# Transformer block with gated attention and adapters: an earlier load of the next x, its statistics behind the routing, another order of score blocks and PSUM banks, and later low halves

## The chip, the cores and the metric

The kernel runs on one core of one Trainium2 chip. The metric is the time of one execution on the device in microseconds (us), the median over several runs. Lower is better.

## What is computed

Eight batches of 256 tokens of width 512 pass through a gated cross-attention and a gated feed-forward part that picks 4 of 64 low-rank adapters for each token. Cut to what matters:

```python
def xattn(q, k, v, q_norm_w, k_norm_w, w_out):     # 16 heads, 4 KV heads, head width 32
    q, k = rope(rms_norm(q, q_norm_w)), rope(rms_norm(k, k_norm_w))
    scores = where(causal, q @ k.T / sqrt(32), -1e30)
    return merge(softmax(scores) @ v) @ w_out.T

def ffn(x, A, B, W, bias):                         # A: 64 x 16 x 512, B: 64 x 512 x 16
    vecs = einsum('arh,bsh->bsar', A, x)
    routes = one_hot(top_k(norm(vecs), 4)).sum() / 4
    v = einsum('bsa,bsar->bsr', routes, vecs)
    return x @ W.T + bias + einsum('bsa,ajr,bsr->bsj', routes, B, v)

x = x + tanh(g_xattn) * xattn(layernorm(x), ctx, ctx, ...)
x = x + tanh(g_ffn) * ffn(layernorm(x), ...)
```

Products that need float32 accuracy are made from three products of a high and a low half (hi*hi, hi*lo, lo*hi), which is why so many tiles come as `_hi` and `_lo`.

## The kernel before, in words

The kernel is written by hand for each engine. `run` calls `step(i, here, before)` on every engine: once for a start (-1, "NX"), for stage 0 ("ANX"), in a hardware loop for stages 1 to 5 ("FANX"), and for stages 6 ("FAN"), 7 ("FA") and 8 ("F"). In stage i, the letters say what is worked on: A is the attention of batch i, F the feed-forward part of batch i-1, N the queries and keys of batch i+1, X the load and the statistics of x for batch i+2. No planner orders the work; each engine executes its instructions in the order in which `step` issues them, and semaphores join the engines.

TensorE's order in a stage is: four scores units, one `adapter_vecs`, four times over; base products mixed with the transposed maxima, the squared norms (`ssq`) and their transpose (`normT`); the transposed scores `scores_T` with the chosen mask (`maskT`) and its spread between them; `attend(0)` and `(1)`; the transposes of q and k; three base products; `attend(2)` and `(3)`; `chosen_sum`; `project`; `delta_high(0)`, `(1)`, `y_transposed(0)`, `delta_low(0)`, `y_transposed(1)`, `delta_low(1)`.

Its results go to six PSUM banks in turn. `_unit_order` (L47) lists the units, a unit's place modulo 6 is its bank, and `take` makes TensorE wait until the bank's last unit has been read, by the semaphore that `READ` names for it. Before the change there are 52 units: yT 0 and 1 lie in banks 0 and 1, proj 0 and 1 in banks 2 and 3, and the next stage begins again with scores 0 to 3 in banks 0 to 3, vecs 0 in bank 4 and scores 4 in bank 5.

VectorE takes the maxima of the scores (`maxima_of`), rotates the next queries and keys between them (`rotate_queries`, L829 to L841, with the semaphore `q_step`; `rotate_keys`, `k_step`), chooses adapters (`route`), multiplies `vecs` by `spread` (`choose`, L900) and sums (L905 to L909), divides by the softmax sums (`inverse_sums`, `quotient`), makes the low halves `low_keys`, `low_queries`, `quotient_lo`, `v_low`, `spread_v`, does `residual` (which ends with y_ready), `statistics` of the next x, `result` and `yT_lo` (L1082). ScalarE does the exponentials and most copies out of PSUM, among them `chosenT` (L738) and `spread` (L749). `squares`, `o_hi` and others share memory with the probabilities; q_hi and q_lo lie in `vecs`, k_hi and k_lo in `roped`.

`tile_of` (L279) gives a unit of `scores_T` its head group, key block and query tile. Units 0 to 3 are the first tile. Of the second tile, each group's diagonal block (key block 1) comes first and its full block next: diagonal, full, diagonal, full. GpSimd masks the eight diagonal blocks (L1130); attend(2) waits for all of them and for the twelve exponentials. GpSimd also adds the bias into `x_out` (L1121) once the old x_out is stored.

SyncE issues the DMAs in its own order: values, x_res, the two shift rows of the negated maxima (L368), the next x and ctx (after k_roped), 24 copies into `q_stack` and `k_stack` (after the low halves), and the two halves of the output.

## Time and profile before

| | |
|---|---|
| median of 3 runs | 487.71 us (487.17 to 487.87) |
| profiled execution | 487.68 us, its span 485.9 us |
| mean granted TensorE clock | 0.989 of full |
| TensorE busy | 436.7 us (90%) |
| VectorE busy | 388.2 us (80%) |
| ScalarE busy | 153.1 us (32%) |
| GpSimd busy | 132.1 us (27%) |

The profile is one execution. Times in its rows are us from the start of the span; a row of a timeline gives the start, the busy time of the group, the engine, the line of the kernel, the operation, what it writes from what, and how many instructions are in it. A bracket at its end gives the idle time before it and whose work ended that. Matmuls are pipelined, so a group's time holds the tail of its last product and neighbouring groups overlap. PE is TensorE, DVE VectorE, ACT ScalarE, POOL GpSimd, SPq the queue of SyncE's DMA issues. Stage 5 runs from 290.6 to 343.6, stage 6 to 395.7, stage 7 to 447.2.

### The profile page before, as it was taken

To read this page: it belongs to the slowest core of one execution; us is meant where nothing else is said; L and a number is where in the kernel's file an instruction comes from. 1 tells how busy PE (TensorE), PEld (TensorE's weight loads), DVE (VectorE), ACT (ScalarE), POOL (GpSimd) and SP (SyncE) were. 2 spreads that over 40 slices of the span, in tenths; PEclk is the share of its full clock that TensorE was granted. 3 is DMA by queue.
4 is the path that set the end of the run, shared out by engine and by line. 5 is a ranking of instruction groups with operands and counts; after the bars stand their busy time and mean duration, and the time that the engine had idled before them with its cause. 6 is when DMAs were issued, how large, how long until landed. Compare 5 with 4: busy or idle time off the path is not lost.

```text
span 485.9 us, 8506 instructions
## 1 busy us (share of the span) xinstructions
PE 436.7 (90%) x2678; PEld 332.2 (68%) x2678; DVE 388.2 (80%) x1129; ACT 153.1 (32%) x295; POOL 132.1 (27%) x128
## 2 busy tenths in 40 slices
PE   0246877999999999999999999999999999999997
PEld 0134247856796588848896679758885799568875
DVE  5979988869896989879996989698987974596062
ACT  0453531371026401370127202550227112710320
POOL 3474653050222223051404032222205111502100
PEclk9999897999999999999999999999999999999999
DMA  6875263011521053103511152105400351000001
GB/s 208 313 163 194 98 152 81 31 57 42 141 78 55 0 132 127 40 16 81 135 43 55 38 130 91 55 0 120 136 7 1 77 141 45 2 2 37 8 1 43
DMA packets 23445, 38.59 MB, mean 79 GB/s; under 512 B 4672, under 2 KB 11968, under 8 KB 23424
## 3 DMA queue, kind: packets, MB, share of 16 engines
q1 hardware_dynamic: 21888, 33.74, 25.2%
q10 hardware_dynamic: 1152, 4.19, 2.3%
q0 software_dynamic: 384, 0.39, 0.4%
q8 instruction: 11, 0.18, 0.2%
q14 instruction: 10, 0.08, 0.1%
HBM read 18.25 MB, written 4.19 MB: 46 GB/s over the span
## 4 chain that ended last, share of the span: by engine, by line
PE 48%; issue 20%; DVE 15%; POOL 8%; ACT 6%; DMA 2%; PEldq 0%; SPq 0%; PEld 0%; POOLq 0%; DVEq 0%; ACTq 0%
PE bank L416 21%; PE acc L416 13%; PE bank L442 6%; POOL probs L1130 4%; ACT probs L697 4%; POOL r_rms L1139 3%; PE bank L536 2%; PE bank L467 2%; DVE stats L801 2%; ACT spread L749 1%; DMA vecs<-in_kw 1%; PE bank L503 1%; DVE yT_lo L1082 1%; DVE roped L841 1%; DVE x_out L994 1%
## 5 line engine op out<-in xcount | busy, mean ns | idle before, releaser
L1130 POOL TENSOR_SCALAR_AFFINE_SELECT probs<-probs 128x512 f32<-128x512 f32 x64 | 53.2, 862 | 126.0 <-ACT probs L697 125.9
L869 DVE CUSTOM_DVE_ANT_0 probs<-bank,const 128x128 f32<-128x128 f32 (+1 forms) x256 | 74.1, 351 | 9.5 <-PE bank L442 8.1
L697 ACT ACTIVATE probs<-bank 128x512 f32<-128x512 f32 x96 | 50.9, 675 | 25.3 <-PE bank L503 25.3
L721 ACT ACTIVATE probs<-bank 128x512 f32<-128x512 f32 x32 | 19.1, 598 | 109.4 <-PE bank L416 109.4
L442 PE MATMUL bank<-k_stack,q_stack 96*128 96x256 f32 x256 | 42.6, 310 | 10.4 <-PEq L438 6.7
L1139 POOL TENSOR_TENSOR r_rms<-r_rms,minus_half 128x1 f32<-128x1 f32 x16 | 21.5, 1345 | 108.4 <-DVE r_rms L983 108.4
L442 PEld LDWEIGHTS bank<-k_stack,q_stack 96*128 96x128 f32 x256 | 36.9, 210 | 15.1 <-PEq L438 7.6
L416 PE MATMUL bank<-yT_hi,w_a_hi 128*128 128x256 f32 x256 | 41.6, 285 | 0.0
L416 PE MATMUL bank<-yT_hi,w_a_lo 128*128 128x256 f32 x256 | 41.1, 283 | 0.0
L416 PE MATMUL bank<-yT_lo,w_a_hi 128*128 128x256 f32 x256 | 41.0, 283 | 0.0
L787 ACT CAST yT_hi<-bank 128x512 fp32r<-128x512 f32 x16 | 9.4, 587 | 97.0 <-PE bank L427 97.0
L503 PE MATMUL bank<-q_stack,k_stack 97*128 97x512 f32 x96 | 36.3, 470 | 3.3 <-DMA q_stack<-minus_max 2.8
L900 DVE TENSOR_TENSOR vecs<-vecs,spread 128x512 f32<-128x512 f32 x32 | 20.0, 685 | 23.4 <-ACT spread L749 23.4
L416 PEld LDWEIGHTS bank<-yT_hi,w_a_hi 128*128 128x128 f32 x256 | 35.4, 191 | 0.7 <-DVE maxima L869 0.4
L416 PEld LDWEIGHTS bank<-yT_lo,w_a_hi 128*128 128x128 f32 x256 | 35.2, 191 | 0.0
L416 PEld LDWEIGHTS bank<-yT_hi,w_a_lo 128*128 128x128 f32 x256 | 35.2, 191 | 0.0
L416 PE MATMUL acc<-w_b_hi,u_hi 128*128 128x512 f32 x128 | 34.3, 390 | 0.1
L416 PE MATMUL acc<-w_b_lo,u_hi 128*128 128x512 f32 x128 | 34.3, 389 | 0.0
L416 PE MATMUL acc<-w_b_hi,u_lo 128*128 128x512 f32 x128 | 33.3, 402 | 0.0
L1121 POOL TENSOR_TENSOR x_out<-x_res,gated_bias 128x1024 f32<-128x1024 f32 x8 | 20.4, 2548 | 36.2 <-DMA out<-x_out 19.6
L503 PEld LDWEIGHTS bank<-q_stack,k_stack 97*128 97x128 f32 x96 | 18.2, 205 | 16.0 <-ACT spread L749 8.0
L416 PEld LDWEIGHTS acc<-w_b_hi,u_hi 128*128 128x128 f32 x128 | 23.9, 188 | 5.5 <-DVE u_hi L947 0.5
(129 smaller groups left out, 837.7 us busy)
## 6 DMA issues: line engine op xcount, KB each, us to landing
q_stack<-vecs SPq DMA_DIRECT2D x96, 128.0 KB, 2.4
x_next<-in_x SPq DMA_DIRECT2D x8, 512.0 KB, 3.6
x_res<-in_x SPq DMA_DIRECT2D x8, 512.0 KB, 3.5
out<-x_out SPq DMA_DIRECT2D x16, 256.0 KB, 2.0
k_stack<-roped SPq DMA_DIRECT2D x84, 32.0 KB, 1.9
probs<-in_weights ACTq DMA_DIRECT2D x3, 512.0 KB, 8.6
ctx_next<-in_ctx SPq DMA_DIRECT2D x8, 128.0 KB, 3.4
in_yT<-in_weights ACTq DMA_DIRECT2D x2, 512.0 KB, 6.7
```

The lines of the kernel that those rows point to most:

```text
L416: ins = nc.tensor.matmul(out, l, r, start=(first and k == 0), stop=(last and k == len(terms) - 1), skip_group_check=True)
L442: ins = nc.tensor.matmul(ps[:, k * SEQ:(k + 1) * SEQ], q_stack[0:SHIFT_ROW, h, t * P:(t + 1) * P], k_stack[0:SHIFT_ROW, h // GROUP, :], st ...
L467: ins = nc.tensor.matmul(ps[q * HD:(q + 1) * HD, 0:SEQ], pick[:, parity * HD:(parity + 1) * HD], squares[:, 2 * q + parity, :], start=(par ...
L503: nc.tensor.matmul(ps[:, :], k_stack[0:SHIFT_ROW + 1, g, kb * P:(kb + 1) * P], q_stack[0:SHIFT_ROW + 1, g * GROUP:(g + 1) * GROUP, t * P:( ...
L536: ins = nc.tensor.matmul(ps[g * HD:(g + 1) * HD, :], l, pr, start=(kb == 0), stop=(kb == t), skip_group_check=True)
L697: nc.scalar.activation(to, bank("st", u)[:, :], ACT.Exp).then_inc(S["exp_done"], 1)
L721: nc.scalar.activation(squares[:, 2 * v:2 * v + 2, :], ps, ACT.Square).then_inc(S["squared"], 1)
L869: dve.tensor_tensor_reduce(slot, ps[:, k * SEQ:k * SEQ + keys], mask[:, 2 * P - keys:2 * P], 1.0, LOWEST, ALU.add, ALU.max, maxima[:, t * ...
L900: dve.tensor_tensor(part, part, spread[:, 2 * v:2 * v + 2, :], ALU.mult).then_inc(S["picked"], 1)
L1121: pool.tensor_tensor(x_out[:, :, :], x_res[:, :, :], gated_bias[:, :].unsqueeze(1).broadcast_to([P, TILES, DIM]), ALU.add).then_inc(S["bia ...
L1130: pool.affine_select(out=block_, in_=block_, compare_op=ALU.is_ge, fill=0.0, base=0, pattern=[[0, GROUP], [1, P]], channel_multiplier=-1). ...
L1139: pool.tensor_tensor(r_rms[:, t:t + 1], r_rms[:, t:t + 1], minus_half[:, 0:1], ALU.pow).then_inc(S["y_rooted"], 1)
```

## The change

Six edits, in the order of the diff.

1. The unit `normT` is gone: the transposed norms go to the second half of the bank of `ssq`, which is free again when the norms have been taken. After `vsum` three empty units come, and `proj` comes ahead of `yT` in the list. The order in which TensorE works doesn't change, only the banks: with 54 units, proj 0 and 1 have banks 2 and 3, yT 0 and 1 have banks 4 and 5, and banks 0 and 1 at the start of a stage were last used by the transposed q(1) and k.
2. `tile_of` orders the second tile's blocks so that units 4 to 7 are the four diagonal blocks and 8 to 11 the full ones. GpSimd's masks wait for exponential u + 1.
3. SyncE loads the rows of x for batch i+2 when both normalizations of x_next are done (the fifth q_step), ahead of the two shift rows, and ctx when k_norm has been made (the second k_step) instead of after k_roped.
4. ScalarE's copy of `chosenT` is made by VectorE, between `route` and `choose`.
5. The two bn_stats of the next x are a function of their own (`row_statistics`) with a semaphore of their own. In stages 1 to 5 they stand on VectorE behind `route` and ahead of the copy of chosenT; the rest of `statistics` stays behind `residual`. In the start and in stage 0 they stay in place.
6. In stages 1 to 6 `low_keys` and `low_queries` stand behind `v_low` instead of among the quotients.

```diff
--- before.py
+++ after.py
@@ -48,14 +48,15 @@
     u = []
     for v in range(4):
         u += [("A", "scores", 4 * v + k) for k in range(4)] + [("F", "vecs", v)]
-    u += [("A", "maxT", 0), ("F", "ssq", 0), ("F", "normT", 0)]
+    u += [("A", "maxT", 0), ("F", "ssq", 0)]
     u += [("A", "st", n) for n in range(4)]
     u += [("F", "maskT", 0)] + [("A", "st", n) for n in range(4, 6)]
     u += [("F", "spread", v) for v in range(4)] + [("A", "st", n) for n in range(6, 12)]
     u += [("A", "pv", 0), ("A", "pv", 1), ("N", "qkT", 0), ("N", "qkT", 1), ("N", "qkT", 2)]
     u += [("A", "pv", 2), ("A", "pv", 3), ("F", "vsum", 0)]
 
-    u += [("A", "yT", 0), ("A", "yT", 1), ("A", "proj", 0), ("A", "proj", 1)]
+    u += [("-", "none", n) for n in range(3)]
+    u += [("A", "proj", 0), ("A", "proj", 1), ("A", "yT", 0), ("A", "yT", 1)]
     return u
 
 
@@ -197,7 +198,7 @@
             yT_hi_ready=2, vecs_ready=4, squared=4, ssqT_ready=1, minus_ready=1, exp_done=12, chosenT_ready=1,
             spread_ready=4, o_hi_ready=2, v_hi_ready=1, q_hi_ready=2, k_hi_ready=1,
 
-            yT_lo_ready=2, maxed=32, norms_taken=1, routed=1, stat_step=10, q_step=8, k_step=5, q_roped=2, k_roped=1, picked=4,
+            yT_lo_ready=2, maxed=32, norms_taken=1, routed=1, row_stats=2, stat_step=8, q_step=8, k_step=5, q_roped=2, k_roped=1, picked=4,
             vsum_ready=1, sums_taken=2, norm_step=4, quotient_ready=2, o_lo_ready=2, v_lo_ready=1, u_hi_ready=2, q_lo_ready=2, k_lo_ready=1,
             x1_ready=2, y_step=4, rms_ready=1, var_ready=2, y_ready=2, out_ready=2, route_step=5, sum_step=2,
 
@@ -262,8 +263,8 @@
 
 
         READ = {"yT": lambda n: ("yT_lo_ready", n + 1), "scores": lambda n: ("maxed", 2 * n + 2),
-                "vecs": lambda n: ("vecs_ready", n + 1), "ssq": lambda n: ("ssqT_ready", 1),
-                "maxT": lambda n: ("minus_ready", 1), "normT": lambda n: ("norms_taken", 1),
+                "vecs": lambda n: ("vecs_ready", n + 1), "ssq": lambda n: ("norms_taken", 1),
+                "maxT": lambda n: ("minus_ready", 1),
                 "st": lambda n: ("exp_done", n + 1), "maskT": lambda n: ("chosenT_ready", 1),
                 "spread": lambda n: ("spread_ready", n + 1),
                 "pv": lambda n: (("sums_taken", "quotient_ready")[n % 2], n // 2 + 1),
@@ -278,7 +279,7 @@
 
         def tile_of(u):
 
-            return (u, 0, 0) if u < KV else ((u - KV) // 2, 1 - (u - KV) % 2, 1)
+            return (u % KV, 1 if u // KV == 1 else 0, 1 if u >= KV else 0)
 
         def chain(eng, name, batch):
 
@@ -328,8 +329,14 @@
         @block.sync
         def _(sp):
             def load_x(n):
+                load_rows(n)
+                load_ctx(n)
+
+            def load_rows(n):
                 sp.dma_start(x_next[:, :, :], a["x"][n].rearrange("(t p) c -> p t c", p=P)
                              ).then_inc(S["x_loaded"], 16)
+
+            def load_ctx(n):
                 sp.dma_start(ctx_next[:, :, :], a["ctx"][n].rearrange("(t p) c -> p t c", p=P)
                              ).then_inc(S["ctx_loaded"], 16)
 
@@ -363,6 +370,9 @@
                         wait(sp, "y_ready", i - 1)
                     if here != "ANX":
                         load_res(i)
+                    if "X" in here and "F" in here:
+                        wait(sp, "q_step", i + 1, 5)
+                        load_rows(i + 2)
                     wait(sp, "minus_ready", i)
                     for t in range(TILES):
                         sp.dma_start(q_stack[SHIFT_ROW:SHIFT_ROW + 1, :, t * P:(t + 1) * P].bitcast(F32),
@@ -375,8 +385,8 @@
                         wait_split(sp, 7)
                         load_res(i)
                 if "X" in here and "F" in here:
-                    wait(sp, "k_roped", i + 1)
-                    load_x(i + 2)
+                    wait(sp, "k_step", i + 1, 2)
+                    load_ctx(i + 2)
                 if "N" in here:
                     wait(sp, "k_lo_ready", i + 1)
                     wait(sp, "q_lo_ready", i + 1)
@@ -472,7 +482,7 @@
 
                 def norms_transposed():
                     wait(pe, "ssqT_ready", f)
-                    ps = take("normT", 0)
+                    ps = bank("ssq", 0)[:, SEQ:]
                     for t in range(TILES):
                         ins = nc.tensor.transpose(ps[:, t * P:(t + 1) * P], ssqT[:, t * P:(t + 1) * P], ident)
                     ins.then_inc(S["normT_done"], 1)
@@ -733,10 +743,6 @@
                 if "A" in here:
                     for u in range(4):
                         exponentials(u)
-                if "F" in here:
-                    wait(act, "maskT_done", f)
-                    nc.scalar.copy(chosenT[:, :], bank("maskT", 0)[:, :].bitcast(BF16)[:, 0:SEQ]
-                                   ).then_inc(S["chosenT_ready"], 1)
                 if here == "ANX":
                     for c in (4, 5, 6):
                         wait_split(act, c)
@@ -793,16 +799,20 @@
 
         @block.vector
         def _(dve):
-            def statistics(n):
-
-                did, settle = chain(dve, "stat_step", n)
+            def row_statistics(n):
+
                 wait(dve, "x_loaded", n)
                 for t in range(TILES):
-                    did(dve.bn_stats(stats[:, t, :], x_next[:, t, :]))
+                    dve.bn_stats(stats[:, t, :], x_next[:, t, :]).then_inc(S["row_stats"], 1)
+
+            def statistics(n):
+
+                did, settle = chain(dve, "stat_step", n)
                 wait(dve, "ctx_loaded", n)
                 for t in range(TILES):
                     did(dve.bn_stats(k_stats[:, t, :], ctx_next[:, t, :]))
-                settled_wait(dve, "stat_step", n, 4)
+                settled_wait(dve, "stat_step", n, 2)
+                settled_wait(dve, "row_stats", n)
                 for t in range(TILES):
                     did(dve.bn_aggr(aggr[:, t, :], stats[:, t, :]))
                     did(dve.bn_aggr(k_aggr[:, t, :], k_stats[:, t, :]))
@@ -875,7 +885,7 @@
                 did, settle = chain(dve, "route_step", f)
                 wait(dve, "normT_done", f)
                 dve.tensor_copy(norms[:, :, 0:ADAPTERS].rearrange("p t (q a) -> p t q a", q=4),
-                                bank("normT", 0)[:, 0:TILES * P].rearrange("p (t q a) -> p t q a", t=TILES, q=4
+                                bank("ssq", 0)[:, SEQ:SEQ + TILES * P].rearrange("p (t q a) -> p t q a", t=TILES, q=4
                                                                           )[:, :, :, 0:RANK]
                                 ).then_inc(S["norms_taken"], 1)
                 settled_wait(dve, "norms_taken", f)
@@ -1004,6 +1014,7 @@
                     dve.memset(wanted[:, :, :], -1.0).then_inc(S["fills"], 1)
                     dve.memset(chosen[:, :, :], 0.0).then_inc(S["fills"], 1)
                     dve.wait_ge(S["fills"], 5)
+                    row_statistics(n)
                     statistics(n)
                     tables(dve, "q_tables", HEADS, qw_b, q_cos, q_sin)
                     dve.wait_ge(S["q_tables"], 4 * TILES)
@@ -1018,6 +1029,7 @@
                         rotate_queries(n, 0, 1, "A" in here)
                     maxima_of(i, range(8, HEADS))
                 if here == "ANX":
+                    row_statistics(n)
                     statistics(n)
                     split_lo(dve, 5)
                     split_lo(dve, 6)
@@ -1034,6 +1046,11 @@
                     split_lo(dve, 7)
                 if "F" in here:
                     route(f)
+                    if "X" in here:
+                        row_statistics(n + 1)
+                    wait(dve, "maskT_done", f)
+                    dve.tensor_copy(chosenT[:, :], bank("maskT", 0)[:, :].bitcast(BF16)[:, 0:SEQ]
+                                    ).then_inc(S["chosenT_ready"], 1)
                     choose(f, "A" in here)
                 if "A" in here:
                     inverse_sums(i, 0)
@@ -1042,15 +1059,10 @@
                     low_queries(n, 0)
                     low_queries(n, 1)
                     low_keys(n)
-                if "N" in here and "F" in here:
-                    low_keys(n)
                 if "A" in here:
                     inverse_sums(i, 1)
                     quotient_lo(i, 0)
                     quotient(i, 1)
-                if "N" in here and "F" in here:
-                    low_queries(n, 0)
-                    low_queries(n, 1)
                 if "A" in here:
                     quotient_lo(i, 1)
                 if "F" in here:
@@ -1060,6 +1072,10 @@
                     spread_v(0, u_hi, v_hi, "u_hi_ready")
                     spread_v(1, u_hi, v_hi, "u_hi_ready")
                     v_low(f)
+                    if "N" in here:
+                        low_keys(n)
+                        low_queries(n, 0)
+                        low_queries(n, 1)
                     if "A" not in here:
                         spread_low(f, 0)
                         spread_low(f, 1)
@@ -1086,6 +1102,7 @@
                 if "F" in here:
                     result(f, 1)
                 if here == "ANX":
+                    row_statistics(n + 1)
                     statistics(n + 1)
 
             run(dve, step)
@@ -1126,7 +1143,7 @@
 
                         t, g = u // KV, u % KV
                         block_ = (probs1[:, g, 1, :] if t else probs0[:, g, :]).rearrange("p (n q) -> p n q", n=GROUP)
-                        settled_wait(pool, "exp_done", i, 5 + 2 * g if t else g + 1)
+                        settled_wait(pool, "exp_done", i, u + 1)
                         pool.affine_select(out=block_, in_=block_, compare_op=ALU.is_ge, fill=0.0, base=0,
                                            pattern=[[0, GROUP], [1, P]], channel_multiplier=-1
                                            ).then_inc(S["masked"], 1)
```

## Rows read from the trace of the kernel before

**Rows 1.** Table of engines by stretch, stage 5: busy us (instructions) per engine, granted clock, DMA.

```profile
290.60:343.60 53.00, 52.31 (x333) 40.32 (x333) 46.70 (x141) 17.36 (x35) 13.21 (x12) 1.00 0.27 72
```

**Rows 2.** Timeline of TensorE, end of stage 4: start us, us, instruction.

```profile
287.57 2.09 PE L416 MATMUL acc<-w_b_hi,u_lo 128*128 128x512 f32 x8
...
290.07 1.58 PE L442 MATMUL bank<-k_stack,q_stack 96*128 96x256 f32 x8 [0.41 <-DVE yT_lo L1082]
...
291.49 0.64 PE L416 MATMUL bank<-yT_hi,w_a_hi 128*128 128x256 f32 x4
```

**Rows 3.** Timeline of TensorE, end of stage 6.

```profile
393.64 2.10 PE L416 MATMUL acc<-w_b_hi,u_lo 128*128 128x512 f32 x8
...
396.54 0.64 PE L416 MATMUL bank<-yT_hi,w_a_hi 128*128 128x256 f32 x4
```

**Rows 4.** Timeline of TensorE, stage 5.

```profile
310.85 1.10 PE L503 MATMUL bank<-q_stack,k_stack 97*128 97x512 f32 x4
...
320.03 0.94 PE L416 MATMUL acc<-w_w_lo,yT_hi 128*128 128x512 f32 x3
...
321.05 1.92 PE L536 MATMUL bank<-probs,ones 128*32 128x512 f32 x16
...
340.18 0.60 PE L427 MATMUL bank<-const,scratch 128*128 128x128 f32 x4
```

**Rows 5.** Timeline of GpSimd, same stage.

```profile
317.19 3.62 POOL L1130 TENSOR_SCALAR_AFFINE_SELECT probs<-probs 128x512 f32<-128x512 f32 x3 [2.17 <-ACT probs L697]
```

**Rows 6.** Timeline of ScalarE, same stage.

```profile
313.21 0.40 ACT L738 COPY chosenT<-bank 128x256 bf16<-128x256 bf16 x1
...
314.43 2.12 ACT L749 CAST spread<-bank 128x512 bf16<-128x512 f32 x4
...
316.33 3.18 ACT L697 ACTIVATE probs<-bank 128x512 f32<-128x512 f32 x6
```

**Rows 7.** Timeline of all engines, end of stage 0.

```profile
75.53 0.59 ACT L787 CAST yT_hi<-bank 128x512 fp32r<-128x512 f32 x1 [2.72 <-PE bank L427]
...
78.34 1.05 PE L416 MATMUL bank<-yT_hi,w_a_hi 128*128 128x256 f32 x4
...
79.44 0.29 DVE L869 CUSTOM_DVE_ANT_0 probs<-bank,const 128x128 f32<-128x128 f32 x1
```

**Rows 8.** Timeline of VectorE, stage 5, and the line L801 (ns min/median/max).

```profile
315.21 2.50 DVE L900 TENSOR_TENSOR vecs<-vecs,spread 128x512 f32<-128x512 f32 x4 [3.04 <-ACT spread L749]
...
338.67 0.55 DVE L988 TENSOR_SCALAR scratch<-x_res,r_aggr,r_rms 128x512 f32<-128x512 f32 x1 [0.44 <-POOL r_rms L1139]
...
L801 DVE BATCH_NORM_STATS2 stats<-x_next x16: 674/680/694, 4.4 to 339.7; 128x6 f32<-128x512 f32 x16
```

**Rows 9.** Timeline of TensorE, stage 7.

```profile
425.69 1.92 PE L536 MATMUL bank<-probs,ones 128*32 128x512 f32 x16 [0.76 <-POOL probs L1130]
```

**Rows 10.** Timeline of VectorE, stage 7.

```profile
432.24 0.69 DVE L937 TENSOR_TENSOR o_lo<-scratch,o_hi 128x512 fp32r<-128x512 f32 x1 [0.69 <-ACT o_hi L701]
```

**Rows 11.** Timeline of the DMA issues by SyncE, stage 5.

```profile
307.37 1.17 SPq L368 DMA_DIRECT2D q_stack<-minus_max  x2
...
328.08 1.81 SPq L225 DMA_DIRECT2D q_stack<-vecs  x3
```

**Rows 12.** GpSimd in the timeline of that stage; and L833 (ns min/median/max).

```profile
293.55 2.66 POOL L1121 TENSOR_TENSOR x_out<-x_res,gated_bias 128x1024 f32<-128x1024 f32 x1 [3.71 <-DMA out<-x_out]
...
L833 DVE TENSOR_TENSOR scratch<-scratch,q_sin x32: 411/426/2627, 13.3 to 358.8; 128x256 f32<-128x256 f32 x32
```

**Rows 13.** Timelines of GpSimd and VectorE, stage 7.

```profile
400.69 2.40 POOL L1121 TENSOR_TENSOR x_out<-x_res,gated_bias 128x1024 f32<-128x1024 f32 x1 [9.14 <-issue]
...
401.00 0.42 DVE L869 CUSTOM_DVE_ANT_0 probs<-bank,const 128x256 f32<-128x256 f32 x1
```

**Rows 14.** DMA issues by line: KB each, median us from issue to landing.

```profile
x_next<-in_x SPq DMA_DIRECT2D x8, 512.0 KB, 3.6
...
q_stack<-minus_max SPq DMA_DIRECT2D x16, 8.0 KB, 1.8
```

More of the change, by code:

```diff
@@ L795, in _ @@
         def _(dve):
+            def row_statistics(n):
+                wait(dve, "x_loaded", n)
+                for t in range(TILES):
+                    dve.bn_stats(stats[:, t, :], x_next[:, t, :]).then_inc(S["row_stats"], 1)
             def statistics(n):
                 did, settle = chain(dve, "stat_step", n)
-                wait(dve, "x_loaded", n)
-                for t in range(TILES):
-                    did(dve.bn_stats(stats[:, t, :], x_next[:, t, :]))
                 wait(dve, "ctx_loaded", n)
```

## The prediction

> **What bounds the kernel now.** First the table of engines by stretch [rows 1]: in stage 5 TensorE is busy 52.31 of 53.00 us, VectorE 46.70, ScalarE 17.36, GpSimd 13.21, all at the full granted clock. So TensorE sets the time of a stage, and the question is how much of its 53 us is work. The timeline shows that. At the end of middle stage 4 it goes from the first product of `delta_low(1)` at 287.57 to the first adapter product of the next stage at 291.49, 3.92 us [rows 2]. The same instructions take 393.64 to 396.54, 2.90 us, at the end of stage 6, where VectorE has no `statistics` to do [rows 3]. The row between shows why: before `scores(0)` TensorE waits for `yT_lo`, since scores(0) and scores(1) take the banks of yT 0 and 1, which VectorE frees last. The loss is 3.92 - 2.90 = 1.02 us; the ends of stages 1, 3 and 5 show 3.95, 3.95 and 3.96, and stage 2 has the same form, so five such ends lose 5.2 us.
>
> Two more losses lie in the middle of a stage. The last three base products start at 320.03. Their 0.94 holds the tail of the last one; 512 columns at 2.4 GHz put them 0.21 apart, so what follows could start 0.64 to 0.94 later, and I take 0.70. `attend(2)` starts at 321.05, not at 320.73 [rows 4]: GpSimd's last mask ends at 317.19 + 3.62 = 320.81 [rows 5]. And ScalarE copies `chosenT` for 0.40 at 313.21, ahead of two exponentials and the four `spread` copies that start at 314.43 [rows 6]; banks for the last six `scores_T` come free by these copies.
>
> **The change, part by part.** The sum is made against the profiled execution, 487.68 us (its span of 485.9 and 1.8 around it); the median is 487.71, so the two are one number here.
>
> (1) Bank order. The three empty units and proj ahead of yT give scores(0) and (1) the banks of qkT, read long before; proj takes those of scores 2 and 3, yT those of `vecs(0)` and scores(4). TensorE runs from delta_low(1) straight into four score units (0.96 us of work), and yT_lo is wanted only at vecs(0). Will it be ready? VectorE has two bn_stats of 0.68 less there [rows 8], 1.28 as they overlap, and yT_hi(1) is written right after its transposes, so I take the full 1.02, as at the end of stage 6. Five ends: 5.2 us. If yT_lo is late at vecs(0) instead, half remains (a rival below).
>
> (2) End of stage 0. Its row_statistics stays where it was, but the scores still fill the hole: yT_hi(1) is ready at 75.53 + 0.59 = 76.12 and vecs(0) could start there, not at 78.34 [rows 7]: 2.2 us. VectorE's first maximum stays at 79.44, and maxima free the banks from scores(5) on, so part is given back: between 0 and 2.2, I take 1.3, nearer the upper end because the four first maxima are wanted only some 4 us after vecs(0) starts.
>
> (3) `chosenT` on VectorE. Cost there: between nothing visible and about double ScalarE's 0.40, the nearest row of the same copy; I take 0.40. Both it and the two bn_stats (1.28) fall into the 3.04 us in which VectorE idles ahead of its first product with spread at 315.21 [rows 8]. The choice is made near 312.1, the stats are done near 313.4 and the copy ends near 313.8, where the old copy ended at 313.21 + 0.40 = 313.61, and TensorE has base products to do until then, so mask_spread starts within 0.15 of before. ScalarE's two exponentials and the spread copies come earlier, by at most the 0.40, limited by the spread products: I take 0.28. If the cover goes (x not landed), the full 1.7 lies on the path.
>
> (4) Diagonal blocks first. The four masks of the second tile wait for exponentials 5 to 8, not 5, 7, 9, 11. The last starts after exponential 8 of a run of six that starts at 316.33, 0.53 each [rows 6], minus 0.28: about 317.1, and is done near 318.5. attend(2) then waits for exponential 12, 316.33 + 3.18 - 0.28 = 319.2, which is before TensorE comes. It gains 0.32, with (3) 0.60 a stage, six stages (1 to 6): 3.6 us. In stage 7, which has no q and k transposes as cover, the wait is 0.76 [rows 9], with 0.28 that is 1.0 us. The masks now run beside the four products with spread, not beside the three sums; three masks took 3.62 there, though.
>
> (5) Low halves late. The same 1.7 us of VectorE work moves from between the quotients to behind `v_low`: nothing is added, but it loses its use as cover. quotient_lo(1) now waits for ScalarE's o_hi(1), as in stage 7, where the low halves don't exist: 0.69 idle [rows 10]. y_ready(1) before: 338.67 + 0.55 = 339.22 [rows 8]; TensorE wants it at 340.18 [rows 4], 0.96 of slack. After: 339.22 - 0.28 (start of choosing) + 0.69 - 0.2 (half of the 0.4 that fewer masks beside the sums may give; bounds 0 and 0.4) = 339.43, while TensorE comes at 340.18 - 0.60 = 339.58. The slack of 0.96 is used up but for 0.15. I charge 0.15 for six stages, 0.9 us.
>
> (6) What queues behind that. SyncE's 24 copies into the stacks start at 328.08 (three take 1.81) [rows 11]; now they wait until about 331.3, last issue near 345.7, landed some 2 us later, 347.7. Behind them stand the two stores of x_out, then load_values and load_res. The ScalarE copy of vecs(0) waits for all stacks; scores(8) takes its bank at 6.6 us after vecs(0) starts, near 349.4: slack about 1.1 after a copy of 0.6. The rotation into `roped` on VectorE waits for the same. The stores land some 4 us later in the stage, so GpSimd's x_out sum of 2.66 us (293.55) moves from the first rotation to about 7 us after vecs(0). Today one of the two products of L833 runs beside it: such a product takes 0.43 in the median and 2.63 at the longest [rows 12], a loss of 2.2 on VectorE that now goes, or falls on L841. Beside the same GpSimd operation in stage 7 a maximum still takes 0.42 [rows 13]. The Trainium skill, "SBUF — State Buffer", section "Who interferes with whom", says that a VectorE instruction with two SBUF inputs and a GpSimd one that reads SBUF lock each other out for a whole instruction, whoever starts first; the trace agrees, and by it the toss is whether L841 or the sum is first. If L841 is blocked, the maxima of scores 8 to 11 end 2 us late, and vecs(3), which takes a bank of theirs, waits about 0.4: five stages, 2 us. At half: 1.0 us.
>
> (7) x rows ahead of the shift rows. SyncE issues them after the fifth q_step, I estimate near 306, ahead of minus_max (shift rows issued at 307.37, the second 0.6 later) [rows 11]. A shift row alone lands in 1.8, at 309.8; x_next takes 3.6 [rows 14]. Lower bound: no delay. Upper bound: the shift rows' time starts only when x has landed, 306 + 3.6 + 1.8 = 311.4, against scores_T(0) at 310.85 [rows 4]: 0.55. I take none, as the small copy would have to pay nearly both times in full to be late. The Trainium skill, "DMA: Bandwidth & Descriptors", on queues, rings and completion order, says that an increment lands only after every earlier write of that DMA engine, which speaks against this change; by it the shift rows land no sooner than x, 309.6, still ahead of 310.85 and so inside the same bounds. x has landed at 309.6 for the bn_stats near 312.1. ctx follows with 2 us to spare or more. The ssq bank shared with normT changes nothing: its next taker comes after norms_taken either way.
>
> The sum: 5.2 + 1.3 + 3.6 + 1.0 = 11.1; less 0.9 and 1.0, 9.2 us. 487.7 - 9.2 = 478.5.
>
> **Rivals.** (a) VectorE becomes the bound: the masks beside the products with spread cost as much or more than before, and y_ready(1) comes 0.65 after TensorE, which the lost slack makes possible. 0.65 - 0.15 in six stages, and 0.2 more at each for later copies into the stacks: 4 us, 482.5. For it: 339.43 against 339.58; against it: 3.04 of idle time ahead of choosing. (b) The hole at the end moves to vecs(0), as its bank is now that of yT 0 and it multiplies yT_lo at once: half of 5.2 stays, 481.1. (c) The stacks are late for the bank of vecs(0): 0.5 in five stages, 481.0. (d) The other side: the shift rows. Their two copies stand behind 512 KB, and scores_T(0), then the routing's mask, all exponentials and VectorE behind them wait. The gain of 9.2 over five stages is 1.84 each, so it decides when the rows land after 310.85 + 1.84 = 312.7. If x took 5.4 instead of 3.6 there, 306 + 5.4 + 1.8 = 313.2, a loss of 2.35 in five stages: 490.3. Against it: 3.6 is the median of loads issued into a quiet queue, and this one is as quiet. (e) The same with the upper bound of (7) or a little over: 0.6 to 1.2 in five stages, 481.5 to 484.5. (f) The lock of (6) never falls on L841 and maxima that come earlier also end a wait at vecs(2): 476.5.
>
> **How the numbers follow.** Forecast (475.5 to 480.5, with (f)) 0.52; (a) 0.19; (b) 0.10; (c) 0.06; (e) 0.05; more than summed, under 475, 0.02; (d) 0.06, most of it slower, a little within 0.2%. A measurement of this kernel can tell about 0.2%, 1 us. Range 475.0 to 483.5: it takes in the forecast, (b), (c) and most of (a). Faster 0.89, same 0.04, slower 0.07.
>
> **What would show it.** Step 1: no wait for yT_lo before scores, and about 2.9 us from delta_low(1) to vecs(0) in the loop. Step 4: last mask before 319, no GpSimd wait at attend(2), also in stage 7. Step 5: 0.7 idle before o_lo, and a y_transposed(1) that starts with y_ready. Step 6: L833 never over 0.5 in the loop; a long L841 or none; no wait at scores(8). Step 7: scores_T(0) without a DMA wait. Stages near 51.3 us. The forecast is wrong if VectorE's chain from spread to y_ready(1) is longer than 24.3 us, or if scores_T(0) waits for its shift rows.

## The result, and the profile after

The changed kernel takes 485.72 us (median of 8 runs, 485.48 to 486.13), against 487.61 for the kernel before in the same job: a ratio of 0.9964, 95% interval 0.9953 to 0.9975. That is 1.8 us faster, not the 9.2 that I had forecast, and outside my range of 475.0 to 483.5. The span of the profiled execution is 483.9 us against 485.9.

Below, vecs(n) is the n-th `adapter_vecs` of a stage, four products with `w_a_hi` first, and vecs(0) is taken as the start of a stage. The timeline of TensorE in the changed kernel, end of stage 4 and stage 5 (start us, us, instruction), which answers to [rows 2] and [rows 4]:

```profile
284.67 1.21 PE L426 MATMUL acc<-w_b_hi,u_lo 128*128 128x512 f32 x4 [0.20 <-DVE u_lo L957]
285.71 0.61 PE L437 MATMUL bank<-const,scratch 128*128 128x128 f32 x4
286.07 2.10 PE L426 MATMUL acc<-w_b_hi,u_lo 128*128 128x512 f32 x8
288.00 1.11 PE L452 MATMUL bank<-k_stack,q_stack 96*128 96x256 f32 x8
288.95 0.64 PE L426 MATMUL bank<-yT_hi,w_a_hi 128*128 128x256 f32 x4
...
296.54 0.64 PE L426 MATMUL bank<-yT_hi,w_a_hi 128*128 128x256 f32 x4
...
299.37 1.50 PE L452 MATMUL bank<-k_stack,q_stack 96*128 96x256 f32 x8
301.06 0.74 PE L426 MATMUL bank<-yT_hi,w_a_hi 128*128 128x256 f32 x4 [0.19 <-DVE maxima L879]
...
309.04 1.09 PE L513 MATMUL bank<-q_stack,k_stack 97*128 97x512 f32 x4
...
317.96 0.95 PE L426 MATMUL acc<-w_w_lo,yT_hi 128*128 128x512 f32 x3
318.85 1.92 PE L546 MATMUL bank<-probs,ones 128*32 128x512 f32 x16
...
335.79 0.60 PE L437 MATMUL bank<-const,scratch 128*128 128x128 f32 x4
...
337.51 1.20 PE L426 MATMUL acc<-w_b_hi,u_lo 128*128 128x512 f32 x4 [0.20 <-DVE u_lo L957]
338.55 0.61 PE L437 MATMUL bank<-const,scratch 128*128 128x128 f32 x4
...
341.80 0.64 PE L426 MATMUL bank<-yT_hi,w_a_hi 128*128 128x256 f32 x4
```

Of the kernel before, the same places that [rows 2] and [rows 4] leave out: vecs(2), vecs(3), y_transposed(0), and vecs(0) of stage 6.

```profile
299.10 0.74 PE L416 MATMUL bank<-yT_hi,w_a_hi 128*128 128x256 f32 x4
...
303.00 0.64 PE L416 MATMUL bank<-yT_hi,w_a_hi 128*128 128x256 f32 x4
...
337.89 0.60 PE L427 MATMUL bank<-const,scratch 128*128 128x128 f32 x4
...
344.49 0.64 PE L416 MATMUL bank<-yT_hi,w_a_hi 128*128 128x256 f32 x4
```

The wait for `yT_lo` is gone: from delta_low(1) to the first adapter product 286.07 to 288.95, 2.88 us, as at the end of stage 6 before. But vecs(3), at 301.06, comes behind scores that take 1.50 instead of 1.12 and waits for VectorE's maxima, and delta_low(0) waits for `u_lo` at 337.51 ahead of a late y_transposed(1). A table of differences of such starts, for stage 5, shows where each stage's time went (delta is after less before, in us):

| stretch | before | after | delta |
|---|---|---|---|
| vecs(0) to vecs(2) | 7.61 | 7.59 | -0.02 |
| vecs(2) to vecs(3) | 3.90 | 4.52 | +0.62 |
| vecs(3) to y_transposed(0) | 34.89 | 34.73 | -0.16 |
| y_transposed(0) to (1) | 2.29 | 2.76 | +0.47 |
| y_transposed(1) to vecs(0) of the next stage | 4.31 | 3.25 | -1.06 |
| sum | 53.00 | 52.85 | -0.15 |

The timelines of VectorE and GpSimd in the same stage say who did it:

```profile
295.25 0.69 DVE L849 TENSOR_TENSOR roped<-scratch,q_cos 128x512 f32<-128x512 f32 x1
295.97 2.82 DVE L851 TENSOR_TENSOR roped<-roped,scratch 128x512 f32<-128x512 f32 x1
298.71 0.28 DVE L879 CUSTOM_DVE_ANT_0 probs<-bank,const 128x128 f32<-128x128 f32 x1
...
313.14 3.44 DVE L910 TENSOR_TENSOR vecs<-vecs,spread 128x512 f32<-128x512 f32 x4 [1.40 <-ACT spread L755]
316.61 1.54 DVE L915 TENSOR_TENSOR vecs<-vecs 128x1024 f32<-128x1024 f32 x1
318.18 0.69 DVE L917 TENSOR_TENSOR vecs<-vecs 128x512 f32<-128x512 f32 x1
318.91 0.43 DVE L919 TENSOR_TENSOR ssqT<-vecs 128x256 f32<-128x256 f32 x1
...
325.66 0.69 DVE L947 TENSOR_TENSOR o_lo<-scratch,o_hi 128x512 fp32r<-128x512 f32 x1 [0.69 <-ACT o_hi L711]
...
337.90 0.55 DVE L998 TENSOR_SCALAR scratch<-x_res,r_aggr,r_rms 128x512 f32<-128x512 f32 x1 [0.44 <-POOL r_rms L1156]
```
```profile
295.84 2.40 POOL L1138 TENSOR_TENSOR x_out<-x_res,gated_bias 128x1024 f32<-128x1024 f32 x1 [7.64 <-DMA out<-x_out]
310.20 3.59 POOL L1147 TENSOR_SCALAR_AFFINE_SELECT probs<-probs 128x512 f32<-128x512 f32 x6 [11.96 <-ACT probs L707]
315.12 1.95 POOL L1147 TENSOR_SCALAR_AFFINE_SELECT probs<-probs 128x512 f32<-128x512 f32 x2 [1.33 <-ACT probs L707]
```

L851, the second rotation of q, takes 2.82 instead of 0.69: GpSimd's x_out sum began 0.13 us ahead of it. L843 (L833 before) is no longer blocked; the sum only holds up another product. Four products with spread take 3.44 instead of 2.50 ([rows 8]), beside masks that come earlier and end earlier (315.12 + 1.95 = 317.07; before 320.81). o_lo waits 0.69 for ScalarE, and y is ready at 337.90 + 0.55 = 338.45, with TensorE there at 338.55.

The stages outside the loop, in the timeline of all engines (stage 6, then stage 7):

```profile
348.81 2.96 POOL L1138 TENSOR_TENSOR x_out<-x_res,gated_bias 128x1024 f32<-128x1024 f32 x1 [7.76 <-DMA out<-x_out]
348.81 0.69 DVE L851 TENSOR_TENSOR roped<-roped,scratch 128x512 f32<-128x512 f32 x1
```
```profile
400.12 0.59 ACT L735 COPY vecs<-bank 128x512 f32<-128x512 f32 x1 [2.89 <-DMA k_stack<-roped]
...
400.86 1.19 PE L452 MATMUL bank<-k_stack,q_stack 96*128 96x256 f32 x8 [0.46 <-ACT vecs L735]
```
```profile
422.39 1.92 PE L546 MATMUL bank<-probs,ones 128*32 128x512 f32 x16
...
424.44 1.92 PE L546 MATMUL bank<-probs,values 128*32 128x512 f32 x16
```

In stage 6 the sum and L851 began at the same instant and L851 got through, while the sum took 2.96. In stage 7 scores(8) waits 0.46 for a `vecs` copy that waited for the late copies into the stacks; attend(2) comes without a wait for masks, where before it waited 0.76 [rows 9], but attend(3) then stands 2.05 behind it instead of 1.74. From vecs(0) to vecs(0) stage 7 went from 50.56 to 51.58.

The whole difference of the spans, by the starts of vecs(0): end of stage 0 1.64 gained, stage 1 0.37, stages 2 to 5 0.68 together, stage 6 0.25, stage 7 1.02 lost, the last stage 0.08 gained: 2.0 us. The first of these is the least certain: among the eight changed kernels of this study whose code is the same up to there, the first vecs(0) starts between 76.53 and 77.28.

### The profile page after: what moved, and what is told of

It reads as the page before. It is cut to its first block, busy times and chain, and to the rows that moved or that the text cites. A ratio compares the mean times of both kernels' runs of the same rounds, so it can differ in the third digit from the quotient of the medians.

```text
span 483.9 us, 8517 instructions
## 1 busy us (share of the span) xinstructions
PE 435.1 (90%) x2678; PEld 329.0 (68%) x2678; DVE 390.4 (81%) x1137; ACT 151.5 (31%) x287; POOL 124.1 (26%) x128
## 4 chain that ended last, share of the span: by engine, by line
PE 37%; issue 23%; DVE 22%; ACT 7%; POOL 3%; SPq 3%; DMA 2%; DVEq 0%; PEldq 0%; PEld 0%; ACTq 0%; POOLq 0%
PE bank L426 15%; PE acc L426 14%; ACT probs L707 5%; PE bank L452 4%; POOL r_rms L1156 2%; PE bank L477 2%; DVE probs L879 2%; SPq L231 2%; DVE vecs L910 2%; ACT spread L755 1%; SPq L226 1%; DMA vecs<-in_kw 1%; DVE u_lo L957 1%; POOL probs L1147 1%; DMA k_stack<-roped 1%
## 5 line engine op out<-in xcount | busy, mean ns | idle before, releaser
L1147 POOL TENSOR_SCALAR_AFFINE_SELECT probs<-probs 128x512 f32<-128x512 f32 x64 | 46.1, 755 | 93.8 <-ACT probs L707 93.7
L707 ACT ACTIVATE probs<-bank 128x512 f32<-128x512 f32 x96 | 49.1, 634 | 24.8 <-PE bank L513 24.8
L731 ACT ACTIVATE probs<-bank 128x512 f32<-128x512 f32 x32 | 19.1, 598 | 95.2 <-PE bank L426 95.2
L452 PE MATMUL bank<-k_stack,q_stack 96*128 96x256 f32 x256 | 41.5, 308 | 7.5 <-PEq L448 6.5
L513 PE MATMUL bank<-q_stack,k_stack 97*128 97x512 f32 x96 | 34.1, 457 | 3.3 <-DMA q_stack<-minus_max 2.8
L910 DVE TENSOR_TENSOR vecs<-vecs,spread 128x512 f32<-128x512 f32 x32 | 26.5, 887 | 12.2 <-ACT spread L755 12.2
L426 PE MATMUL acc<-w_b_hi,u_lo 128*128 128x512 f32 x128 | 34.9, 407 | 1.0 <-DVE u_lo L957 1.0
```

The costliest lines, as they stand in the source:

```text
L426: ins = nc.tensor.matmul(out, l, r, start=(first and k == 0), stop=(last and k == len(terms) - 1), skip_group_check=True)
L452: ins = nc.tensor.matmul(ps[:, k * SEQ:(k + 1) * SEQ], q_stack[0:SHIFT_ROW, h, t * P:(t + 1) * P], k_stack[0:SHIFT_ROW, h // GROUP, :], st ...
L513: nc.tensor.matmul(ps[:, :], k_stack[0:SHIFT_ROW + 1, g, kb * P:(kb + 1) * P], q_stack[0:SHIFT_ROW + 1, g * GROUP:(g + 1) * GROUP, t * P:( ...
L707: nc.scalar.activation(to, bank("st", u)[:, :], ACT.Exp).then_inc(S["exp_done"], 1)
L731: nc.scalar.activation(squares[:, 2 * v:2 * v + 2, :], ps, ACT.Square).then_inc(S["squared"], 1)
L910: dve.tensor_tensor(part, part, spread[:, 2 * v:2 * v + 2, :], ALU.mult).then_inc(S["picked"], 1)
```

## The experiments

Theory T, after this look: edit 1 is worth about what the rows said, and the rest of the change gives it back on VectorE, most by edit 6 (stores later, so the x_out sum meets L851; low halves no longer a cover; copies into the stacks later), some by edit 2. The rival R: VectorE's chain is the bound anyway, or the x load or the masks are what cost. Each run is compared with the kernel before in its own job, in ratios, with the 95% interval in brackets; us off are of 487.6, and two runs of different jobs are compared by their ratios, which leaves about 1 us either way. Times of a stage or a stretch come from one trace of each kernel. Edit N is N in the list of the change, step N is (N) of the prediction.

**1. Edit 1 alone.** On the kernel before:

```diff
-    u += [("A", "maxT", 0), ("F", "ssq", 0), ("F", "normT", 0)]
+    u += [("A", "maxT", 0), ("F", "ssq", 0)]
...
-    u += [("A", "yT", 0), ("A", "yT", 1), ("A", "proj", 0), ("A", "proj", 1)]
+    u += [("-", "none", n) for n in range(3)]
+    u += [("A", "proj", 0), ("A", "proj", 1), ("A", "yT", 0), ("A", "yT", 1)]
```

> The kernel before with edit 1 alone (normT into the bank of ssq, three empty units, proj ahead of yT). Theory T (the bank order is worth what the rows said, and the late low halves eat it): the five ends at 1.02 us and 1.6 at the end of stage 0, as the trace after the change shows it, so 6.7 us off 487.6, 480.9 (480 to 482), with 2.9 us from delta_low(1) to vecs(0). Rival R (VectorE's chain around the stage is the bound anyway, whatever the banks do): the 1 us reappears as waits for y_ready or for maxima, and the time stays at 485 or above.

Measured: 486.80, ratio 0.9965 (0.9951 to 0.9978), 1.7 us. R by its number, and T was wrong that edit 1 pays by itself. The timeline of its TensorE, VectorE and GpSimd, end of stage 4 and stage 5:

```profile
286.66 2.10 PE L417 MATMUL acc<-w_b_hi,u_lo 128*128 128x512 f32 x8
...
289.54 0.64 PE L417 MATMUL bank<-yT_hi,w_a_hi 128*128 128x256 f32 x4
...
297.57 0.50 PE L443 MATMUL bank<-k_stack,q_stack 96*128 96x256 f32 x2 [0.18 <-DVE maxima L870]
298.26 0.74 PE L417 MATMUL bank<-yT_hi,w_a_hi 128*128 128x256 f32 x4 [0.19 <-DVE maxima L870]
```
```profile
293.14 2.84 DVE L834 TENSOR_TENSOR scratch<-scratch,q_sin 128x256 f32<-128x256 f32 x2
295.90 0.28 DVE L870 CUSTOM_DVE_ANT_0 probs<-bank,const 128x128 f32<-128x128 f32 x1
```
```profile
292.70 2.66 POOL L1122 TENSOR_TENSOR x_out<-x_res,gated_bias 128x1024 f32<-128x1024 f32 x1 [3.71 <-DMA out<-x_out]
```

delta_low(1) to vecs(0) is 2.88, but vecs(0) to vecs(2) is 8.72 instead of 7.61. TensorE has come 1 us nearer to maxima that VectorE takes no earlier, as a product of L834 (L833 before) takes the length of the x_out sum. The 1.06 saved is a wait of 1.11 a little later, in each of the stages 2 to 6. What run 1 keeps lies ahead of them: 1.33 at the first vecs(0) and 0.59 in stage 1.

**2. Low halves early again.** The changed kernel, edit 6 undone:

```diff
+                if "N" in here and "F" in here:
+                    low_keys(n)
                 if "A" in here:
                     inverse_sums(i, 1)
...
                     quotient(i, 1)
+                if "N" in here and "F" in here:
+                    low_queries(n, 0)
+                    low_queries(n, 1)
...
                     v_low(f)
-                    if "N" in here:
-                        low_keys(n)
-                        low_queries(n, 0)
-                        low_queries(n, 1)
```

> The changed kernel with edit 6 undone alone: low_keys and low_queries again among the quotients. Theory T: the copies into the stacks start 3 us earlier, the stores of x_out too, GpSimd's sum no longer meets L851 (its blocked 2.1 us go, vecs(3) comes 0.6 to 0.7 earlier in four or five stages), o_lo waits less for ScalarE, u_lo(1) and y_ready(1) come 0.5 earlier, and scores(8) of stage 7 doesn't wait: 5.5 to 7 us off 485.7, 478.7 to 480.2. Rival R (masks beside the products with spread, or the earlier x load, gave the time back): 484.5 to 486.

Measured: 481.59, ratio 0.9863 (0.9848 to 0.9878); T. Against the 0.9964 of the whole change edit 6 costs 4.9 us (4.4 between the two traces). Stage 5 is 52.20: y_transposed(0) to (1) is 2.29 again, vecs(2) to (3) 3.89. What stays is a product held by the sum, now ahead of vecs(2), which comes 8.03 behind vecs(0) instead of 7.59:

```profile
288.88 2.97 DVE L843 TENSOR_TENSOR scratch<-scratch,q_sin 128x256 f32<-128x256 f32 x2
...
289.15 2.42 POOL L1139 TENSOR_TENSOR x_out<-x_res,gated_bias 128x1024 f32<-128x1024 f32 x1 [4.45 <-DMA out<-x_out]
...
294.13 0.74 PE L426 MATMUL bank<-yT_hi,w_a_hi 128*128 128x256 f32 x4 [0.19 <-DVE maxima L879]
```

**3. The sum behind the first rotated queries.** The changed kernel:

```diff
                     wait(pool, "x_out_free", f)
+                    if "A" in here and "N" in here:
+                        wait(pool, "q_roped", n, 1)
```

> The changed kernel; GpSimd's x_out sum also waits for the first rotated queries (q_roped), so that it can't start ahead of L851. Theory T: L851 at 0.69 in all stages, vecs(3) 0.6 to 0.7 earlier in the four stages in which it was blocked: 2.5 us off 485.7, 483.2 (482.7 to 484.2). Rival R: nothing is gained, since the scores wait for the stacks or the chain further on takes it: 485.2 to 486.

Measured: 482.17, ratio 0.9864 (0.9843 to 0.9884), 4.9 us less than without the wait, with an interval of about 3.7 to 6.0; T's direction, but more than its 2.5. L851 takes 0.69, vecs(2) to (3) 3.80, and the stage 52.00, 0.85 less, not 0.65: 0.72 of it between vecs(2) and (3), and 0.13 as scores_T(0) starts 7.85 behind vecs(3) instead of 7.98. Stages 1 and 7 gain 0.2 as well, so the stages of the trace give 3.9 us. y_transposed(0) to (1) stays at 2.75.

**4. Edit 6 alone,** on the kernel before, by the diff of run 2 the other way round.

> The kernel before with edit 6 alone. Theory T: y_ready(1) and u_lo(1) come some 1 us later against a slack of 0.96, and the x_out sum moves onto L851 in the loop: 0.6 for each of the stages with the lock and up to 0.5 for u_lo: 489.5 to 492.5. Rival R: the slack holds and the lock moves from one VectorE product to another: 487 to 488.5.

Measured: 533.25, ratio 1.0921 (1.0906 to 1.0936). Both numbers missed it by far. The waits of stage 4 of this kernel (engine, what waited, for whom: us in total, times, longest):

```profile
PE bank L416 <- DVE roped L965: 5.9, 1, 5.9
```

In the old order of banks proj(0) takes the bank of the transposed k, which is free only after low_keys, so TensorE stands still for 5.9 us a stage. In this kernel edit 6 can't be had without edit 1. But the stage is 60.9 long, 7.9 more than before. The granted clock makes up some 2.3 us of the rest: it is 1.00 up to the wait and 0.50 (1.2 of 2.4 GHz) from 300.1 to 304.0, right behind it, and 1.00 again from 306.4 on. The first three groups of `project`, two of them shown, take 2.04, 1.91 and 1.91 us, where before they took 1.28, 1.08 and 1.07:

```profile
300.10 2.04 PE L416 MATMUL bank<-w_o_hi,o_hi 128*128 128x512 f32 x4 [5.87 <-DVE roped L965]
301.94 1.91 PE L416 MATMUL bank<-w_o_lo,o_hi 128*128 128x512 f32 x4
```

The mean clock of the whole run is 0.955 against 0.989.

**5. Both repairs:** the diffs of runs 2 and 3 together on the changed kernel.

> The changed kernel with edit 6 undone and GpSimd's x_out sum behind the first rotated queries, so both repairs at once. Theory T (a stage is a loop between TensorE and VectorE in which the two repairs cure different parts: the late u_lo and y_ready, 0.48, and the blocked product ahead of the maxima, 0.46 left in the loop stages of the run with the low halves early): 51.75 us a stage, some 2.3 us under that run, 479.3 (478.7 to 480.2). Rival R (both cure the same blocked product, so the second adds nothing): 481 to 482.

Measured: 479.70, ratio 0.9831 (0.9815 to 0.9847), 8.2 us off, a stage of 51.65. T: the two cure different parts.

**6. Edit 2 undone** in the changed kernel:

```diff
-            return (u % KV, 1 if u // KV == 1 else 0, 1 if u >= KV else 0)
+            return (u, 0, 0) if u < KV else ((u - KV) // 2, 1 - (u - KV) % 2, 1)
...
-                        settled_wait(pool, "exp_done", i, u + 1)
+                        settled_wait(pool, "exp_done", i, 5 + 2 * g if t else g + 1)
```

> The changed kernel with edit 2 undone alone: diagonal, full, diagonal, full. Theory T (the masks now block VectorE's products with spread, 3.44 for four instead of 2.50, and so lengthen the chain from spread to y_ready by 0.3, which TensorE waits for; attend(2) is no longer what sets the stage): faster, 1.5 in the loop and 0.5 in stage 7 off 485.7, 483.7 to 484.6. Rival R (attend(2)'s wait for the masks comes back at 0.3 a stage and 1.3 in stage 7, as I had counted it): 487 to 488.5.

Measured: 483.93, ratio 0.9918 (0.9903 to 0.9933), so edit 2 costs 2.2 us. T. In its stage 5 the four products take 2.50 again, y_transposed(0) to (1) is 2.44 instead of 2.76, and from the q transposes to attend(2) it is 2.09 instead of 1.95: that 0.14 is all that edit 2 had saved there. Stages 2 to 5 give 0.3 each and stage 7, at 51.01, 0.6; stage 6 loses 0.65, as the sum now holds L851 there too (2.89). Another 0.7 comes ahead of the first vecs(0), where the trace can't tell it from the spread between kernels.

**7. Edits 3 and 5 undone** in the changed kernel:

```diff
-                    if "X" in here and "F" in here:
-                        wait(sp, "q_step", i + 1, 5)
-                        load_rows(i + 2)
...
-                    wait(sp, "k_step", i + 1, 2)
-                    load_ctx(i + 2)
+                    wait(sp, "k_roped", i + 1)
+                    load_x(i + 2)
...
-                    if "X" in here:
-                        row_statistics(n + 1)
...
                 if "F" in here and "X" in here:
+                    row_statistics(n + 1)
                     statistics(n + 1)
```

> The changed kernel with edits 3 and 5 undone: the next x and ctx loaded after k_roped, both row statistics again behind residual. Theory T (they are what lets edit 1 pay, as the 1.28 us stood ahead of the maxima, and the maxima set vecs(2) and vecs(3)): the maxima come 1.28 later against TensorE, the x_out sum blocks L849 instead of L851, and vecs(3) comes 0.9 later in five stages: 490 (489 to 491). Rival R (the load ahead of the shift rows costs as much as the statistics give): 485 to 487.

Measured: 490.49, ratio 1.0048 (1.0034 to 1.0063), slower than before. T's number, but not by its mechanism. vecs(2) to (3) is 4.42, no worse than in the changed kernel; the loss is at vecs(0), 4.03 behind y_transposed(1) instead of 3.25, which is my rival (b):

```profile
291.06 1.28 DVE L1094 TENSOR_TENSOR yT_lo<-bank,yT_hi 128x512 fp32r<-128x512 f32 x2
...
291.89 0.72 PE L423 MATMUL bank<-yT_hi,w_a_hi 128*128 128x256 f32 x4 [0.61 <-DVE yT_lo L1094]
```

Run 10 below has neither edit 3 nor 5, with the low halves early, and vecs(0) comes 3.24 behind y_transposed(1): it is beside the late low halves that these two edits are worth 4 us.

**8. Edit 4 undone,** `chosenT` by ScalarE in the changed kernel.

> The changed kernel with edit 4 undone: ScalarE copies chosenT again. Theory T (the copy's move makes the spread copies 0.19 earlier, all of which reaches y_ready, since VectorE's chain starts there): 0.2 in seven stages, 487.0 (486.4 to 487.4). Rival R (VectorE waits anyway): 485.4 to 486.0.

Measured: 486.16, ratio 0.9964 (0.9950 to 0.9978), that of the whole change. Neither number is excluded by the interval; by the two intervals edit 4 is worth less than 0.9 us either way. The trace is for R: stage 5 takes 52.84 against 52.85. Without edit 4 y_transposed(0) comes 0.15 later behind vecs(3), and (1) 0.17 sooner behind (0).

**9. Both repairs and the old order of the blocks:** the diffs of runs 2, 3 and 6 on the changed kernel.

> The run with both repairs (low halves early, x_out sum behind the first rotated queries: 479.7), with edit 2 undone as well, so edits 1, 3, 4 and 5 and the later sum. Theory T (the rows of the runs so far give attend(2) only 0.14 back by edit 2 in a loop stage, while the masks beside the products with spread cost 0.2 ahead of delta_high there and 0.6 in stage 7): 0.1 less in six stages and 0.6 in stage 7, 478.6 (478.2 to 479.4). Rival R (without the late low halves VectorE has slack for the blocked products, and the earlier attend(2) counts): 480.3 to 481.2.

Measured: 478.37, ratio 0.9802 (0.9787 to 0.9817), 9.7 us off, stages near 51.55. T by its number and by its 0.1 in the loop stages; stage 7 gives 0.3, not 0.6. It is the fastest kernel of the study by its median.

**10. Edit 1 and the later sum alone,** the diffs of runs 1 and 3 on the kernel before.

> The kernel before with edit 1 and GpSimd's x_out sum behind the first rotated queries, nothing else. Theory T (in the run with edit 1 alone, 486.8, vecs(2) waited 1.1 us a stage for maxima held up behind a product of L833 that the x_out sum had blocked): 1.1 in five stages less, 481.3 (480.7 to 482.2). Rival R (the 1.28 us of bn_stats ahead of the maxima are what holds them, and the lock is not): 485 to 487.

Measured: 479.53, ratio 0.9831 (0.9816 to 0.9845), 8.2 us off, under T's range, and R is excluded. The sum now starts behind L842, the second rotation, and vecs(2) comes 7.58 behind vecs(0) without a wait:

```profile
292.06 0.64 PE L417 MATMUL bank<-yT_hi,w_a_hi 128*128 128x256 f32 x4
```
```profile
292.43 2.40 POOL L1124 TENSOR_TENSOR x_out<-x_res,gated_bias 128x1024 f32<-128x1024 f32 x1 [8.54 <-DVE roped L842]
```

In the trace stages 2 to 5, near 51.8 instead of 53.0, give 5.0 us, stage 6 0.3, stage 1 0.5, and the first vecs(0) comes 2.8 earlier. Of these 2.8, 1.4 are against run 1, whose code is the same up to there, and so aren't the wait's. Two lines on top of edit 1 bring nearly what everything brings, while edit 1 by itself brought 1.7. The two lines without edit 1 were not run. In the kernel before there was little for them to free: vecs(0) to (2) takes 7.61 and (2) to (3) 3.90, against 7.58 and 3.79 where nothing waits, some 0.14 a stage.

**11. Shift rows first,** ahead of the x rows, in the changed kernel:

```diff
-                    if "X" in here and "F" in here:
-                        wait(sp, "q_step", i + 1, 5)
-                        load_rows(i + 2)
...
                 if "X" in here and "F" in here:
+                    wait(sp, "q_step", i + 1, 5)
+                    load_rows(i + 2)
                     wait(sp, "k_step", i + 1, 2)
```

> The changed kernel, with the rows of x loaded behind the two shift rows instead of ahead of them, still ahead of ctx. Theory T (the order of these two never mattered: nobody waits for the shift rows in the loop, and x is in before its statistics): 485.7 within 0.5. Rival R (the shift rows are late behind 512 KB and hold scores_T(0)): 483.5 or less.

Measured: 486.03, ratio 0.9961 (0.9946 to 0.9976): T, no difference.

**12. Run 5 with the old order of blocks in stage 7 alone.**

```diff
+            if here == "FA" and u >= KV:
+                return ((u - KV) // 2, 1 - (u - KV) % 2, 1)
             return (u % KV, 1 if u // KV == 1 else 0, 1 if u >= KV else 0)
```

> The run with both repairs (479.7), with the old order of the blocks in stage 7 alone, where no transposes of q and k stand ahead of attend(2). Theory T: stage 7 gives 0.6 back, 479.1 (478.6 to 479.5), the fastest together with the run that has the old order everywhere. Rival R (stage 7 was slow for the late copies alone, which this kernel no longer has): 479.7 to 480.5.

Measured: 478.82, ratio 0.9807 (0.9792 to 0.9822), 1.2 less than run 5 by the ratios, with overlapping intervals. T by its number, but from vecs(0) to vecs(0) its stage 7 takes 50.53, in run 5 50.86: 0.33, half of T's 0.6. Against run 9 the intervals overlap too.

## Why the prediction was wrong, point by point

By the starts in the two traces, the terms of the sum came out so (us gained, losses with a minus):

| term | forecast | measured |
|---|---|---|
| (1) y_transposed(1) to vecs(0), ends of stages 1 to 5 | 5.2 | 5.26 |
| (2) first vecs(0) | 1.3 | 1.64 |
| (3), (4) vecs(3) to y_transposed(0), stages 1 to 6 | 3.6 | 1.14 |
| (4) the same in stage 7 | 1.0 | -0.31 |
| (5) y_transposed(0) to (1), stages 1 to 6 | -0.9 | -2.55 |
| (6) vecs(2) to (3), stages 1 to 6 | -1.0 | -2.56 |
| scores(8) of stage 7, rival (c) | 0 | -0.70 |
| all else | 0 | 0.08 |
| sum | 9.2 | 2.00 |

So steps 4, 5 and 6 failed: they took back in VectorE's chain what step 1 gave at the end of the stage.

- **Step 1, 5.2 us, held in the changed kernel, but not by itself.** The five ends of the loop stages did shorten by 1.03 to 1.07 each, and vecs(2) didn't wait, since the sum now held a product behind its maxima. I looked whether yT_lo would be ready at vecs(0), and not at the maxima behind it. Run 1 shows that they are next: 1.06 saved, 1.11 waited at vecs(2). I had the row of the blocked product, [rows 12], and read it as a loss of VectorE, which had slack, instead of as the next wait of TensorE. Run 10 frees it and gets the sum.
- **Step 2, 1.3:** 1.64 measured at the first vecs(0), which the spread between kernels there (0.75) doesn't tell from 1.3, and 0.37 more in stage 1.
- **Step 3** had no cost on the path. Of the 0.28 it was to gain, attend(0) follows the spread products 0.25 earlier, but run 8 shows next to nothing of it in the time. mask_spread was not held up by it.
- **Step 4 failed, and in stage 7 with the wrong sign.** I priced attend(2)'s wait at 0.32, from 0.70 for three base products; they take 0.89 to the next start, and run 6 gives 0.14. Of the 0.60 a stage, attend(2) of stage 5 started 0.26 sooner behind vecs(3), and 0.16 was left at y_transposed(0). And I took the masks beside the products with spread for a gain of 0 to 0.4; from the first product with spread to the end of the sums they make it 6.11 instead of 5.80 (313.14 to 319.25, before 315.21 to 321.01). In stage 7 attend(2) did come the 1.0 earlier, and all of it and 0.3 more was given back at attend(3), proj and delta_high, which wait for VectorE. That 0.3 goes when edit 2 is undone (runs 6 and 12), and also when edit 4 is (run 8).
- **Step 5 failed in size.** I had 0.15 for the lost slack, and it was 0.47. VectorE's chain from the first product with spread to y is 25.31 long, where I had named 24.3 as the point from which the forecast fails. 0.69 for o_hi was right; the other 0.3 in the quotients and 0.3 in the choosing I had not counted, and u_lo(1) was the first wait, ahead of y.
- **Step 6 failed:** 0.4 at half odds was 0.62 to 0.68 in four of five loop stages, since the later stores put the start of the sum in front of L851 nearly every time, and scores(8) of stage 7 lost 0.7 to the late stacks, rival (c), to which I gave 0.06. Run 2 puts steps 5 and 6 together at 4.9 us; I had charged 1.9.
- **Step 7 held:** scores_T(0) waits for no DMA in the loop, the shift rows land after at most 2.5 us, and run 11 shows no difference. Rivals (d) and (e) fell.
- Rival (a), VectorE as the bound, was the right kind, but it priced the slack at y_transposed(1) and the late copies, not the maxima. Nearest to the truth: two engines in one loop that wait for each other at several places, so that a wait taken away at one comes back at the next.

What stays open: what the edits do ahead of the first vecs(0), where kernels of the same code differ by up to 1.4 us in their traces (runs 1 and 10), and whether run 3 gained the 3.9 of its stages or the 4.9 of the ratios, whose interval holds both.

## What to carry to other kernels

When a wait of the engine that sets the time is removed, its next wait for the same partner must be priced in the same sum: if the partner comes no earlier, the gain only moves. Work that is moved later for no cost of its own still moves the DMAs behind it, and with them the start of whatever waits for these; ask which instruction that then meets. An instruction between two others may be the cover of a third engine's latency, and is not free to leave.

## What the runs showed of the hardware

- A VectorE product with both inputs in SBUF that starts just after a GpSimd sum is held for the sum's rest: 2.82 for 0.69, with 0.13 between the starts. When both began at 348.81, VectorE passed and GpSimd was slowed, 2.96 for 2.40. The Trainium skill, "SBUF — State Buffer", section "Who interferes with whom", says that the one that starts first holds the shared ports for its whole instruction, and the other blocks; by that rule, the trace agrees. The maxima, which read PSUM and one SBUF tile (`const`), keep their 0.28 and 0.42 beside the sum.
- The sum held an operation with one SBUF tensor as input too: in stage 1 the normalization takes 1.36 instead of 0.54 while the sum, started at 80.05, runs to 82.45.

```profile
81.38 1.36 DVE L839 TENSOR_SCALAR scratch<-x_next,aggr,rms 128x512 f32<-128x512 f32 x1
```
```profile
80.05 2.40 POOL L1138 TENSOR_TENSOR x_out<-x_res,gated_bias 128x1024 f32<-128x1024 f32 x1
```

- 512 KB of x stand ahead of two copies of 8 KB on the same queue. In stage 5 x was issued at 303.88 and the first copy at 305.54; they took 3.5 and 2.0 to land, so the copy came at 307.5, 0.2 behind x. In stage 1 the copies follow sooner, 94.06 behind 93.00, and take longer, 2.3 to 2.5 instead of 1.8 to 2.0: x lands at 96.6 and the first copy at 96.6. So the large load held the small copies by about half a us where they were issued 1.1 behind it, and by little or nothing at 1.7 behind; scores_T(0) waited for them in neither. By the rule on completion order that the prediction took from the Trainium skill, "DMA: Bandwidth & Descriptors", a copy lands no sooner than the x ahead of it; the trace agrees within the 0.1 us of the reading, but doesn't prove it. With nothing ahead of it (run 11) a copy takes 1.8 to 1.9. The issues of stage 5, and the landing of the sixteen copies of the changed kernel:

```profile
303.88 0.37 SPq L336 DMA_DIRECT2D x_next<-in_x  x1
...
305.54 1.17 SPq L378 DMA_DIRECT2D q_stack<-minus_max  x2
```
```profile
DMA to landing us min/median/max: 1.8/1.9/2.5
```
